# Four graph layers on one core: setup loads inside the first layer's pipeline, and the second layer's row sums collected in PSUM

### Which function is being tuned?

```python
# layer 0: per graph t, a GRU evolves the weight W from graph to graph; out = A[t] @ (h[t] @ W[t])
# layer 1:
norm_adjT = swapaxes(adj, 1, 2) * dinv[:, :, None]
def step(h, i):
    x = h_e[:, i];  x_par = einsum('bj,bjd->bd', norm_adjT[:, i], h)
    r, z = sigmoid(split(x @ W_ioux.T + b_ioux + x_par @ W_iouh.T + b_iouh))
    hc = tanh(x @ W_coux.T + b_coux + x_par * r @ W_couh.T + b_couh)
    h[:, i] = z * x_par + (1 - z) * hc
# layer 2: relu(((1 + eps) x + adj @ x) @ W1 + b1) @ W2 + b2
# layer 3: x + relu(conv of the normalised x)
```

### What was edited?

Five things:

1. Setup: two graphs of states are loaded first, the others four at a time inside the pipeline. The first layer's weights come by ScalarE's DMA queue; the second layer's weights and the biases are loaded, turned and copied inside the first steps. VectorE and GpSimd exchange the two parts of `bdiag` that they clear.
2. The band is loaded in eight parts during the pipeline, and its transposes run three steps earlier, as do the copies, within VectorE's steps.
3. The last four `turn_h` alternate between two banks; the empty matmuls at the drain and after node 0 are fewer.
4. In the node chain the wide products of node n-1 are summed by TensorE (matmul by the identity) into the same PSUM bank as the near sums, in one or two parts; VectorE no longer adds them, nor the near sums, to `xpb`. It reads one row of the bank at every node and adds it to `xpb`'s row (`row_base`). Rows beyond the first half of a block stay with VectorE's addition for two of eight nodes.
5. The bias `b2` is added for two graphs in one matmul by the identity, instead of one matmul per graph by a row of ones.

```diff
@@ sync @@
-            sp.dma_start(x_res[:, 0:PRO, :], x[0:PRO, :, :].rearrange("t n d -> n t d")).then_inc(s_xload[0], 16)
...
-            sp.dma_start(coef[:, 0:(N - 1) * BAND].rearrange("b (n i) -> b n i", i=BAND), band).then_inc(s_cts, 16)
+            sp.dma_start(x_res[:, 0:2, :], x[0:2, :, :].rearrange("t n d -> n t d")).then_inc(s_xfirst, 16)
+            pipeline(sp, T, [(6, store_at), (2, load_adj), (2, load_x4), (6, store_adjn), (4, load_biases),
+                             (5, load_weights2), (8, load_band)])
@@ scalar @@
+            act.wait_ge(s_xfirst, 16)
+            weights(w_nat[:, W_IH:W_IH + 3, :], "L0_gnn_W_ih", s_wload[0])
...
-                              (4, relu_a), (6, copy_xa), (14, copy_ht)])
+                              (4, relu_a), (6, copy_xa), (14, copy_ht), (5, copy_weights1), (7, copy_weights2)])
@@ vector @@
-            v.memset(bdiag[:, near_cols:near_cols + 3 * far_cols], 0.0).then_inc(cleared, 1)
-            dve.wait_ge(s_wload, 16 * NW)
+            v.memset(bdiag[:, 0:CLEARED], 0.0).then_inc(cleared, 1)
...
+                if t < 2:
+                    dve.wait_ge(s_xfirst, 16)
+                else:
+                    dve.wait_ge(s_xload[q % 3], 16 * (q // 3 + 1))
...
             def add_wide(n):
-                dve.wait_ge(s_p2, mults(n))
...
-                add_rows(n + 2, tile[:, 0:wide_rows(n), :], s_wide, adds)
+                rest = range(n + 2 + len(summed_rows(n)), n + 2 + wide_rows(n))
+                if rest:
+                    dve.wait_ge(s_p2, mults(n))
+                    add_rows(rest[0], wide_tile(n)[:, rest[0] - n - 2:wide_rows(n), :], s_wide, adds)
...
-                if k == BLK - 1 and n < N - 1:
-                    add_near(m + 1, 0, 1)
+                if 0 < n < N - 1:
+                    dve.wait_ge(s_sum, sums(n))
+                    if k == BLK - 1:
+                        dve.wait_ge(s_acc, m + 1)
+                    need(dve, s_wide, adds[0])
+                    v.tensor_tensor(row_base[:, :], base, acc_banks[(n + 1) // BLK % 2][:, (n + 1) % BLK * T:((n + 1) % BLK + 1) * T],
+                                    ALU.add).then_inc(s_base, 1)
+                    base = row_base[:, :]
...
-                    v.tensor_tensor(xp_a, xpb[:, n + 1, :], c_zx, ALU.add).then_inc(s_xa, 1)
+                    v.tensor_tensor(xp_a, base, c_zx, ALU.add).then_inc(s_xa, 1)
...
-                if m > 0 and k == 0:
-                    add_near(m, 2, 4)
-                if m > 0 and k == 1:
-                    add_near(m, 5, 7)
@@ tensor @@
-            pe.wait_ge(s_wload, 16 * NW)
...
-                    unread(4 if t >= T - 6 else 2)
+                    unread(2)
...
-                             (13, coef_turns), (14, drain)])
+                             (10, coef_turns), (14, drain), (4, turn_weights1), (7, turn_weights2)])
+            def wide_sums(n, gap):
+                ahead = rows_ahead(n - 1) if n > 0 else []
+                part = ahead if gap == 0 else [r for r in summed_rows(n - 1) if r not in ahead] if n > 0 else []
+                if not part:
+                    return 0
+                target, c = part[0] // BLK, part[0] % BLK
+                if gap == 0:
+                    pe.wait_ge(s_p2, mults(n - 1))
+                elif target == (n + 1) // BLK:
+                    pe.wait_ge(s_base, n)
+                opens = opens_bank(target)
+                ins = add(acc_banks[target % 2][:, c * T:(c + len(part)) * T], ident[:, :],
+                          wide_tile(n - 1)[:, part[0] - n - 1:part[-1] - n, :].rearrange("p n b -> p (n b)"), opens)
+                if gap == 0:
+                    ins.then_inc(s_sum, 1)
+                return (len(part) + 1) // 2
...
-            EARLY = (2, 2, 2, 2, 3, 1, 0, 0)
+            EARLY = (0, 1, 2, 3, 4, 2, 0, 0)
+            EARLY_AHEAD = (0, 0, 1, 1, 2, 0, 0, 0)
...
-                filled = near_early(m, k, 0) + far(m, k, 0)
+                filled = wide_sums(n, 0) + near_early(m, k, 0) + far(m, k, 0)
...
-                filled = near_early(m, k, 1) + far(m, k, 1)
+                filled = wide_sums(n, 1) + near_early(m, k, 1) + far(m, k, 1)
...
-                add((banks[2], banks[6])[p % 2][:, j * P:(j + 1) * P], ones[0:1, :], b2_bc[0:1, :], j == 0)
+                add((banks[2], banks[6])[p % 2][:, 0:2 * P], ident[:, :],
+                    b2_bc[:, :].rearrange("p (a n) -> p a n", a=1).to_broadcast([P, 2, P]), True)
```

More of the change, by code:

```diff
@@ L26 @@
 GB = P // BLK
-PRO = 24
+LATE = 23
 RING = 2 * UN
@@ L148, in graph_layers @@
         near_cols = o
+        CLEARED = near_cols
         first = sb("first", [P, 52 * T])
@@ L179, in graph_layers @@
         s_const = sem("const_ready")
-        s_wload, s_wload3 = sem("weights_loaded"), sem("stage3_weights_loaded")
-        s_xload = [sem("x_head_loaded"), sem("x_rest_loaded")]
+        s_wload, s_wload3 = [sem("weights1_loaded"), sem("weights2_loaded")], sem("stage3_weights_loaded")
+        s_bload, s_pload = sem("biases_loaded"), sem("pool_vector_loaded")
+        s_xload = [sem(f"x_loaded{i}") for i in range(3)]
+        s_xfirst = sem("x_first_loaded")
         s_wt_ps = sem("w_turned")
@@ L211, in graph_layers, with turn_bank @@
         bR, bZ, bN, bAT, bSB, bXA, bW, bO = banks
+        LAST_TURNS = T - 4
+        def turn_bank(t):
+            return bN if t >= LAST_TURNS and t % 2 == 0 else bW
         def ring(w):
@@ L250, in wide_rows, with wide_tile, summed_rows, rows_ahead @@
             return max(0, min(cnt_of[n % BLK], N - 1 - n) - 1)
+        def wide_tile(n):
+            return p2 if n % 2 == 1 else p2_far
+        def summed_rows(n):
+            last = n + 1 + wide_rows(n)
+            if n % BLK in (BLK - 3, BLK - 2):
+                last = min(last, (n // BLK + 1) * BLK + BLK // 2 - 1)
+            return list(range(n + 2, last + 1)) if wide_rows(n) else []
+        def rows_ahead(n):
+            return [r for r in summed_rows(n) if r // BLK == (n + 2) // BLK][:BLK // 2]
+        def sums(n):
+            return sum(1 for i in range(n) if rows_ahead(i))
         def mults(n):
@@ L383, in _ @@
[L383 to L397, removed]
-                    load_late()
+            def load_four(c):
+                some = slice(c * UN, (c + 1) * UN)
+                sp.dma_start(x_res[:, some, :], x[some, :, :].rearrange("t n d -> n t d")).then_inc(s_xload[c % 3], 16)
@@ new lines, in load_x4, with load_biases @@
+            def load_x4(t, q, u, w):
+                if t == 1:
+                    sp.dma_start(x_res[:, 2:UN, :], x[2:UN, :, :].rearrange("t n d -> n t d")).then_inc(s_xload[0], 16)
+                    load_four(1)
+                if t % UN == 3 and t // UN + 2 < T // UN:
+                    load_four(t // UN + 2)
+                if t == LATE:
+                    load_late()
+            def load_biases(t, q, u, w):
+                if t != 0:
+                    return
+                c0 = 0
+                for name in ("L0_gnn_b_ih", "L0_gnn_b_hh", "L1_gnn_b_ioux", "L1_gnn_b_iouh", "L1_gnn_b_coux",
+                             "L1_gnn_b_couh", "L2_gnn_b1", "L3_gnn_ln_gamma", "L3_gnn_ln_beta"):
+                    c = d[name].shape[0] // P
+                    sp.dma_start(b_nat[c0:c0 + c, :], d[name].rearrange("(c p) -> c p", p=P)).then_inc(s_bload, 16)
+                    c0 += c
@@ L400, in load_late, with load_weights2 @@
+            def load_weights2(t, q, u, w):
+                if t != 0:
+                    return
+                for i, name in ((W_IX, "L1_gnn_W_ioux"), (W_IH1, "L1_gnn_W_iouh"), (W_CX, "L1_gnn_W_coux"),
+                                (W_CH, "L1_gnn_W_couh")):
+                    c = d[name].shape[0] // P
+                    sp.dma_start(w_nat[:, i:i + c, :], d[name].rearrange("(c p) k -> p c k", p=P)).then_inc(s_wload[1], 16)
             def load_late():
@@ L427, in store_adjn, with load_band @@
                 sp.dma_start(dst, an_s[:, u, :]).then_inc(s_anout[u], 16)
[L429 to L435, removed]
-            sp.dma_start(coef[:, 0:(N - 1) * BAND].rearrange("b (n i) -> b n i", i=BAND), band).then_inc(s_cts, 16)
+            def load_band(t, q, u, w):
+                if t not in BAND_LAST:
+                    return
+                t0 = t + 1 - BLK
+                sp.wait_ge(s_wt_sb, WT_COPIES)
+                for i in range(UN):
+                    sp.wait_ge(s_anout[i], 16 * ((t + 1) // UN))
+                band = bass.AP(an_scr.tensor, t0 * N * N + 1, [[N * N, t + 1 - t0], [N + 1, N - 1], [1, BAND]])
+                sp.dma_start(coef[t0:t + 1, 0:(N - 1) * BAND].rearrange("b (n i) -> b n i", i=BAND), band).then_inc(s_band, 16)
+            sp.dma_start(x_res[:, 0:2, :], x[0:2, :, :].rearrange("t n d -> n t d")).then_inc(s_xfirst, 16)
+            pipeline(sp, T, [(6, store_at), (2, load_adj), (2, load_x4), (6, store_adjn), (4, load_biases), (5, load_weights2), (8, load_band)])
             def load_near(e):
```

(113 more changed lines are left out.)

84 lines of the change are left out of this document (33 added, 51 removed).

### What did one profiled run look like?

One profiled execution on the slowest core, in us unless ns is written; L12 is line 12 of the kernel. 1 busy time (PEld: TensorE's weight loads), 2 busy tenths in 40 slices (PEclk: granted clock), 3 DMA queues, 4 the chain that ended last, 5 costly groups with the idle time before them and its releaser, 6 DMA issues. The chain is left out here.

```text
span 785.6 us, 19469 instructions
## 1 busy us (share of the span) xinstructions
PE 713.2 (91%) x4770; PEld 614.1 (78%) x4770; DVE 657.4 (84%) x3043; ACT 470.6 (60%) x1464; POOL 245.3 (31%) x565
## 2 busy tenths in 40 slices
PE   2899999999998888898888999998889999999997
PEld 1689888988887777777777787877778788888884
DVE  3899999999956887888888888888887577788866
ACT  1689999999974443444444444434443476666664
POOL 3455566665534410020001100000000365555542
PEclk9999999999999999999999999999995899999999
DMA  8423322332234774333334432333321223333323
GB/s 219 140 86 97 105 85 83 91 87 83 82 26 125 127 112 121 109 83 96 94 97 127 113 89 86 105 86 103 102 62 45 76 62 91 106 107 109 108 68 95
DMA packets 117830, 76.40 MB, mean 97 GB/s; under 512 B 28984, under 2 KB 108348, under 8 KB 117348
## 3 DMA queue, kind: packets, MB, share of 16 engines
q1 hardware_dynamic: 116280, 73.79, 34.4%
q0 software_dynamic: 1440, 1.38, 1.4%
HBM read 53.78 MB, written 21.33 MB: 96 GB/s over the span
## 5 line engine op out<-in xcount | busy, mean ns | idle before, releaser
L1106 PE MATMUL bank<-xh,w_t 128*128 128x128 f32 (+1 forms) x642 | 135.2, 298 | 4.7
L723 ACT ACTIVATE rg<-bank,bias 128x64 f32<-128x64 f32 x128 | 40.3, 315 | 153.4 <-PE bank L1106 153.4
L1106 PEld LDWEIGHTS bank<-xh,w_t 128*128 128x128 f32 x642 | 98.6, 197 | 21.8 <-DVE xh L991 20.9
L629 POOL TENSOR_TENSOR rs<-mv,epsc 128x2 f32<-128x2 f32 x96 | 19.5, 203 | 234.0 <-DVE mv L1045 233.7
L1106 PE MATMUL bank<-terms,w_t 128*128 128x64 f32 x254 | 56.0, 303 | 28.3 <-DVE terms L984 27.3
L1106 PEld LDWEIGHTS bank<-terms,w_t 128*128 128x128 f32 x254 | 39.3, 195 | 49.6 <-DVE terms L984 49.0
L596 POOL DMA_DIRECT2D bdiag<-an_scr x36 | 22.0, 617 | 173.8 <-DVE xh L1017 157.6
L632 POOL TENSOR_TENSOR rs<-rs,mhalf 128x2 f32<-128x2 f32 x96 | 71.5, 744 | 7.5
L1005 DVE TENSOR_TENSOR wide<-first,xh 128x384 f32<-128x384 f32 (+3 forms) x126 | 65.4, 519 | 4.6 <-DVE xh L991 0.3
L744 ACT ACTIVATE hc<-bank,bias 128x64 f32<-128x64 f32 x128 | 40.2, 314 | 46.6 <-PE bank L1106 44.1
L1106 PE MATMUL bank<-w_s,w_t 128*128 128x128 f32 x384 | 59.9, 292 | 6.6 <-DVE w_s L920 5.0
(11 more groups left out here) (144 smaller groups left out, 2140.0 us busy)
## 6 DMA issues: line engine op xcount, KB each, us to landing
first<-c_scr SPq DMA_DIRECT2D x15, 320.0 KB, 3.5
first<-c_scr SPq DMA_DIRECT2D x15, 288.0 KB, 4.1
first<-in_adj_dram SPq DMA_DIRECT2D x64, 64.0 KB, 1.8
at_scr<-slots SPq DMA_DIRECT2D x64, 64.0 KB, 1.6
ae_scr<-slots SPq DMA_DIRECT2D x64, 64.0 KB, 1.7
an_scr<-first SPq DMA_DIRECT2D x64, 64.0 KB, 1.7
bdiag<-ae_scr SPq DMA_DIRECT2D x32, 128.0 KB, 2.2
bdiag<-at_scr SPq DMA_DIRECT2D x32, 128.0 KB, 2.4
```

The source lines that it names most:

```text
L629: g.tensor_tensor(rs[:, :, 0:1], mv[:, :, 1:2], epsc[:, 0:2].rearrange("p (a b) -> p a b", b=1), ALU.add).then_inc(q_ve[i], 1)
L723: a.activation(rg[:, :], bR[:, col:col + T], ACT.Sigmoid, bias=bias[:, 2:3]).then_inc(s_r2, 1)
L1106: return mm(out_, l, r, start=start, stop=True, skip_group_check=True)
```

### What were the times without the change?

| what | value |
|---|---|
| median of 3 runs | 787.04 us (786.72 to 792.23) |
| the profiled execution: its time, its span | 787.38 us, 785.6 us |
| PE busy | 713.2 us (91%), 4770 matmuls |
| DVE (VectorE) busy | 657.4 us (84%), 3043 instructions |
| ACT (ScalarE) busy | 470.6 us (60%), 1464 |
| POOL (GpSimd) busy | 245.3 us (31%), 565 |
| mean granted TensorE clock | 0.983 |

### What happened to the run time?

The kernel now needs 3.7% less time.

| | before | after |
|---|---|---|
| median | 786.88 us (784.28 to 792.23, 4 runs) | 757.85 us (756.76 to 762.23, 4 runs) |
| ratio | | 0.9633, 95% interval 0.9569 to 0.9697 |
| profiled execution, span | 787.38 us, 785.6 us | 756.97 us, 755.2 us |
| PE busy | 713.2 us (91%) | 702.4 us (93%) |
| DVE busy | 657.4 us (84%) | 631.2 us (84%) |

The kernel is 29 us faster. The busy times don't tell where: TensorE and VectorE stand at nearly the same shares. So the span is cut at events that both traces have: the first `rg` of the chain of nodes (ScalarE's reset gate of node 0), the state operation of nodes 0, 16, 24, 120 and 126 (VectorE, `xh<-terms,fresh`), and the first and last `x3` of the last two layers (VectorE adds the product of `w2`, once for two graphs).

The account below looks back on a forecast made before the run. Each stretch had its own limit: setup loads at the start, node 0's coefficients at the hand-over, the chain of states in layer 2. 787.0 - 8.5 - 4.5 - 4 - 1 = 769 us, 8 times in 10 between 757 and 779.

Parts of the forecast that it names:

- -4 in the chain of nodes: Layer 2's chain of states: net -4 us, from a 22 us gain against costs of 6 and 12 us.
- The paired bias of layer 3 takes away 32 of its calls: Layer 3: adding the bias for two graphs at once saves 32 calls, -1 us.
- The statistics wait only for two states and for VectorE's clearing: Start: statistics no longer wait for all 17 setup loads; up to 11 us earlier, 2.5 given back, -8.5 us.
- The coefficients' wait of 3.11 us: Hand-over to layer 2: node 0's wait goes; alternating banks and fewer empty matmuls give perhaps 1.5 us more, -4.5 us.
- Five of eight nodes gain 0.3 us over 15 groups: Layer 2's chain: nearly all 64.7 us of additions leave VectorE, but most nodes hid theirs; -22 us.
- A one-row addition at every node: Layer 2's chain: VectorE's new one-row addition shows by about 0.05 us per node, +6 us.
- TensorE must wait for the wide products before the product of `rx`: Layer 2's chain: summing wide products first holds hc back about 0.2 us at half the nodes, +12 us.
- The strongest counter-case: Chain: rx's product 0.3 us later at all 127 nodes, no VectorE gain, +38 us, 811 us; slower by over 1%: 0.03.

### Why was the prediction right, and where it was not?

The prediction was 769 us (757 to 779), made of -8.5 us at the start, -4.5 at the hand-over to the second layer, -4 in the chain of nodes and -1 in the last two layers. Measured were 757.85 us against 786.88: faster as forecast, inside the range by less than a microsecond, and for a reason that the sum did not hold. That the number came in is in good part luck.

The main cause of the outcome: of the 30.4 us between the two profiled executions, 23.4 are the bias `b2`, which had been added by a matmul of one row of ones, one per graph. With that call put back alone, the pipeline of the last two layers, from its first pair of graphs to its last, took 144.47 us, as against 144.46 before the change and 121.09 after it, and the kernel 787.77 us. A 128-row matmul for each graph, twice the calls of the change, took 122.09 us there; a one-row matmul for two graphs 132.70 us. So each call with one row between calls with 128 rows costs 0.37 us more than a 128-row call, and the number of calls is worth 1 us.

Point by point:

- "The paired bias of layer 3 takes away 32 of its calls: -1 us." This is the term that was furthest off, by 22.4 us. The mechanism that it priced, fewer calls, is worth just that 1 us. It did not look at what one call did to its neighbours: in the trace before the change a one-row call held TensorE 0.42 us where a 128-row call of the same columns holds it 0.22 us, came 0.10 us late and slowed the next product. TensorE stood idle only once, for 0.4 us, in that whole pipeline, so what the calls hold of it is time of the kernel: 61 times 0.37 us are 22.4 us, and 1.0 us is the number of calls. The Trainium skill, page TensorEngine Tiling (Array Packing), section Tiling Modes, says "Changing tiling mode (not just tile) drains the TensorE". The 0.10 us lost before the call and the 0.10 us behind it would fit such a drain; that the one-row call runs in another mode is shown by no trace here. The Trainium skill, page TensorE: Matmul & The Clock Gate, Part 2, says of the N columns that stream through the array: "This is why throughput is purely `N cycles`". By that a one-row call and a 128-row call of the same columns take the same time; here a one-row call of 256 columns cost 0.37 us more than a 128-row call of the same columns, and the measurement decides.
- "The statistics wait only for two states and for VectorE's clearing": up to 11 us earlier, 2.5 us given back, -8.5 us. Right: 11.5 us earlier (6.17 against 17.69 us), of which 9.3 were left at the first new GRU weight and 9.1 at the last.
- The coefficients' wait of 3.11 us goes, and 1.5 us more, -4.5 us. Right in sum, -4.55 us from the last new GRU weight to node 0's state, though 0.91 us of the wait stayed. So 2.2 us came from the wait and 2.35 from the rest; which of the other edits gave these was not tried.
- "Five of eight nodes gain 0.3 us over 15 groups: -22 us", from wide rows leaving VectorE. This failed. Net of the two costs below, one place in the block of eight became 0.12 us shorter, and none of the others became shorter. With the near sums read row by row and the wide rows left to VectorE, 96 nodes took 272.4 us; with the wide rows summed by TensorE in the better place of its order 278.1 us. Moving them gained nothing and cost 5.8 us. Once relieved, VectorE waited behind TensorE instead, 46 us in all for `hc`, the sums and the z gate. And its load had not been the limit: with the near sums alone read row by row it was busier than before, 246.6 against 237.7 us of the same 270, and the chain was shorter. A node with nine wide rows took 3.12 us after the change and 3.11 before.
- A one-row addition at every node, about 0.05 us of it visible: +6 us. Wrong in sign, taken with what it replaces, which the sum left out: with the wide rows on VectorE as before, the one-row read in place of three near additions per eight nodes made 96 nodes 5.7 us shorter (the order of TensorE's near products differs too between these kernels).
- TensorE must wait for the wide products before the product of `rx`: +12 us. Right in mechanism and nearly in size. With the sum moved behind TensorE's other products that need nothing new, but still ahead of the product of `rx`, the same work took 11.2 us less over 96 nodes and 13.7 over the chain from node 0 to 126 without nodes 16 to 24, and TensorE's wait for the wide products fell from 16.3 to 4.4 us. In all the chain from node 0 to 126 became 9.9 us longer (365.7 to 375.6 us) instead of 4 us shorter.
- Not in the sum at all: the clock. Before the change TensorE's granted clock fell from 1.00 to 0.50, from 2.4 to 1.2 GHz, near the end of the chain; in the profile after it, it did not. Nodes 120 to 126 and the way into the last two layers took 34.3 us before and 28.8 after, 5.5 us. That this is the clock and not the new chain is seen in two kernels that had the low clock there: the one with the old chain within the change took 34.3 us, and the one with the new chain and a one-row bias for two graphs 34.1 us.

Against the terms of the sum, the chain came out 14 us longer, the last two layers 22 us shorter, and the way into them, which had no term, 3.3 us shorter: errors with opposite signs are why the number came near. The strongest counter-case, `rx`'s product delayed at every node with nothing gained on VectorE, was in its mechanism what happened in the chain, at 11 us and not 38.

### What carries over to other kernels?

A matmul with one contraction row (a bias by a row of ones) was not a small matmul among neighbours that use all rows (0.37 us more per call here): in a stage bound by TensorE, try the identity on a bias that is spread over all partitions in its place, and compare the starts of the neighbours, not its duration. When work moves from one engine to another that is nearly as busy, ask what the receiving engine will wait for and what stands behind that wait in its order; put the operation with the late input behind all that is ready. When a chain's total scatters, cut it at events that all traces have, so that a transfer's luck and the clock don't hide a difference of 10 us.

### What did the hardware show that was not expected?

The one-row call's price of 0.37 us, above. And the fall of the clock near the end of the chain, which followed no part of the change that was tried. Windows of the kernel before (us, then busy time of each engine, the granted clock, DMA share, GB/s):

```profile
580.00:590.00 10.00, 8.29 (x53) 6.68 (x54) 8.83 (x33) 3.73 (x14) 0.00 (x0) 1.00 0.15 46
590.00:600.00 10.00, 9.46 (x40) 8.15 (x40) 7.95 (x32) 3.80 (x14) 0.00 (x0) 0.56 0.00 0
600.00:610.00 10.00, 9.91 (x44) 9.66 (x45) 6.19 (x28) 4.34 (x15) 0.00 (x0) 0.50 0.35 105
```

and after:

```profile
580.00:590.00 10.00, 9.05 (x59) 7.92 (x59) 8.04 (x34) 3.85 (x14) 0.00 (x0) 1.00 0.12 38
590.00:600.00 10.00, 8.96 (x55) 7.41 (x55) 7.71 (x34) 4.14 (x15) 0.00 (x0) 1.00 0.00 1
```

Before the fall TensorE was busy 8.29 of 10 us, and its longest idle time in them was 0.56 us; at the low clock it shows as busier, 9.46 and 9.91, while it does less, 40 and 44 matmul records instead of 53: a slow engine looks like a loaded one. After the change it had 59 and 55 records in the same two stretches, and the clock stayed at 1.00. But that is not the new chain's doing alone: with the same chain, the kernel with the one-row bias for two graphs had it at 0.50 from about 604 to 620 us, the one with a 128-row bias for each graph from 611 to 615, and the one with a one-row call per graph not at all. With the near sums alone read row by row the clock fell from 581 to 591 us, and with the first sum later in TensorE's order it did not. Over whole executions the kernel before had a mean granted clock of 0.965 to 0.983 in all that are on record with one, and the kernel after 1.00, 1.00, 0.995 and 0.991. What sets the fall off stays open.
